# Score products that stream all 128 rows of TensorE instead of 75 or 79

**Trace summary.** How to read it: one execution, slowest core, us unless ns; L and a number is a source line. 1 busy time by engine, 2 the same in 40 slices (tenths; PEclk the granted TensorE clock), 3 DMA queues, 4 the chain that set the end, 5 groups by cost and what they waited for, 6 DMA issues and landing times.

```text
span 1158.0 us, 17670 instructions; the slowest of 8 cores (1144.3 to 1158.0 us)
## 1 busy us (share of the span) xinstructions
PE 938.6 (81%) x6385; PEld 507.5 (44%) x6414; DVE 757.5 (65%) x1234; ACT 659.6 (57%) x1252; POOL 118.5 (10%) x341
## 2 busy tenths in 40 slices
PE   5664987468556877777878887998999999999997
PEld 4442865346333332323433332454555455455453
DVE  0353501233788899999778998656666876786870
ACT  0332221244325685765455787885794786787686
POOL 0110001333434000000000000001100000000000
PEclk9956986656755796877666899798897997999898
DMA  3598700653432011102020211034133233214000
GB/s 100 140 174 222 151 18 1 170 133 94 96 102 73 1 38 38 24 15 70 0 81 1 59 38 39 2 71 112 25 80 70 59 71 77 54 43 102 12 2 6
DMA packets 75096, 77.10 MB, mean 67 GB/s; under 512 B 10139, under 2 KB 66651, under 8 KB 72883
## 3 DMA queue, kind: packets, MB, share of 16 engines
q1 hardware_dynamic: 75010, 75.97, 28.0%
HBM read 51.97 MB, written 23.78 MB: 65 GB/s over the span
## 4 chain that ended last, share of the span: by engine, by line
PE 42%; DVE 18%; DMA 7%; ACT 6%; issue 5%; SPq 3%; POOL 1%; another core or an unknown queue 0%; DVEq 0%; ACTq 0%; POOLq 0%
PE net_psum L1041 11%; PE net_psum L1085 11%; PE net_psum L1060 11%; DVE net_rest L1301 6%; DVE net_top_a L1297 5%; DVE net_top_b L1317 4%; ACT net_probs L1209 4%; DMA k_cross<-net_side_parts 3%; PE net_psum L1068 1%; DVE net_partial L1311 1%; PE net_psum L1167 1%; DMA qs_cross<-net_shift_rows_x 1%; PE net_psum L1158 1%; PE net_psum L1144 1%; PE net_psum L1114 1%
## 5 line engine op out<-in xcount | busy, mean ns | idle before, releaser
L1209 ACT ACTIVATE net_probs<-net_psum,net_exp_bias_plain 128x512 f32<-128x512 f32 (+1 forms) x464 | 283.0, 687 | 63.3 <-PE net_psum L1060 61.3
L1311 DVE TENSOR_REDUCE net_partial<-net_psum 128x1 f32<-128x512 f32 (+1 forms) x416 | 253.6, 664 | 70.9 <-PE net_psum L1041 70.0
L1041 PE MATMUL net_psum<-ks_cross,qs_cross 75*128 75x512 bf16 (+1 forms) x768 | 220.1, 376 | 29.8 <-DVE net_rest L1301 24.8
L1060 PE MATMUL net_psum<-qs_cross,ks_cross 75*128 75x256 bf16 (+1 forms) x1248 | 222.0, 290 | 21.9 <-ACT net_probs L1209 13.7
L1085 PE MATMUL net_psum<-net_probs,net_values_x 128*32 128x256 f32 (+1 forms) x2496 | 186.9, 418 | 14.6 <-ACT net_probs L1209 12.9
L1060 PEld LDWEIGHTS net_psum<-qs_cross,ks_cross 75*128 75x128 bf16 (+1 forms) x1248 | 112.7, 103 | 129.0 <-ACT net_probs L1209 64.7
L1209 ACT ACTIVATE net_probs<-net_psum,net_exp_bias_topk 128x512 f32<-128x512 f32 (+1 forms) x208 | 133.8, 685 | 59.7 <-PE net_psum L1068 42.6
L1196 ACT ACTIVATE net_below<-net_psum 128x512 bf16<-128x512 f32 (+1 forms) x208 | 115.6, 596 | 35.6 <-PE net_psum L1060 35.5
L1297 DVE MAX8 net_top_a<-net_psum 128x8 f32<-128x1601 f32 x64 | 116.7, 1824 | 25.7 <-PE net_psum L1041 25.5
L1041 PEld LDWEIGHTS net_psum<-ks_cross,qs_cross 75*128 75x128 bf16 x768 | 68.5, 105 | 118.7 <-DVE net_partial L1311 34.0
L1317 DVE MAX8 net_top_b<-net_rest 128x8 f32<-128x1601 f32 x64 | 116.9, 1826 | 1.7
(11 more groups left out here) (255 smaller groups left out, 960.7 us busy)
## 6 DMA issues: line engine op xcount, KB each, us to landing
ks_cross<-k_cross SPq DMA_DIRECT2D x72, 300.2 KB
net_values_x<-v_cross SPq DMA_DIRECT2D x6, 864.0 KB
k_cross<-net_side_parts SPq DMA_DIRECT2D x24, 192.0 KB
qs_cross<-q_parts SPq DMA_DIRECT2D x24, 150.0 KB, 7.0
v_cross<-net_side_rows SPq DMA_DIRECT2D x24, 144.0 KB
q_parts<-w_mod_sb SPq DMA_DIRECT2D x15, 192.0 KB, 2.2
q_parts<-w_first_sb SPq DMA_DIRECT2D x15, 192.0 KB, 2.3
qs_self<-q_parts SPq DMA_DIRECT2D x16, 150.0 KB, 3.2
```

What stands on the lines that cost most here:

```text
L1041: last = pe.matmul(out[:, at:at + c1 - c0], qs[l][g][0:rows_q, h, qt * 128:qt * 128 + 128], ks[l][g][0:rows_q, h, c0:c1], start=True, stop ...
L1060: last = pe.matmul(bank("st", l, n, u)[0:p, i * width:(i + 1) * width], ks[l][g][0:rows_q, h, c * 128:c * 128 + p], qs[l][g][0:rows_q, h, ...
L1209: act.activation(probs[0:p, slot["probs", l, n, c][0], q0:q0 + BANK], bank("st", l, n, u)[0:p, :], ACT.Exp, bias=exp_bias["topk" if kind = ...
L1311: dve.tensor_reduce(out, psum[:, first_bank, 0:k * width].rearrange("p (k n) -> p k n", k=k), AX.X, ALU.max, negate=True).then_inc(s_free[ ...
```

**Starting point.**

| | before |
|---|---|
| device time, median of 3 runs | 1164.98 us (1163.15 to 1168.43) |
| profiled execution: its own time, and its span | 1159.9 us, 1158.0 us (slowest core) |
| mean granted TensorE clock of the eight cores | 0.811 to 0.829 |
| busy: PE, DVE, ACT, POOL | 938.6, 757.5, 659.6, 118.5 us |
| DVE busy from 350 to 700 us, 50 us at a time | 42.8, 47.7, 46.9, 47.7, 37.9, 44.1, 48.3: 315.3 us |
| granted clock in the same stretches | 0.60, 0.91, 0.74, 0.77, 0.67, 0.70, 0.90 |
| granted clock, 200 to 350 us, 50 us at a time | 0.60, 0.64, 0.60 |
| weight load of 75 rows (L1060) and of 128 (L1068) | 103 and 104 ns |
| 512-column product of 75 rows (L1041), of 128 (L1068) | 433 and 449 ns |
| chain that ended last: PE, DVE, DMA, ACT | 42%, 18%, 7%, 6% of the span |

**Task.**

```python
# layer 1: attention in shifted windows of 64 tokens, then top-k cross-attention
scores = einsum('bnqhd,bnkhd->bnhqk', q, k) / sqrt(D); attn = softmax(scores)
...
scores = einsum('bqhd,bkhd->bhqk', q, k) / sqrt(D)      # k: 1601 context rows
top_s, top_i = top_k(scores, 16); attn = softmax(top_s) # and the sum over those 16 values
...
# layer 2: full self-attention over 256 tokens, then full cross-attention over 1601 rows
attn = softmax(einsum('bhnd,bhsd->bhns', q, k) * SCALE)
...
# layer 3: full cross-attention over 1601 rows
attn = softmax(einsum('bqhd,bkhd->bhqk', q, k) / sqrt(dh))
out = x_q + (einsum('bhqk,bkhd->bqhd', attn, v) @ Wp + bp)
```

**Patch.** Both kinds of score product take 128 rows of both operands. Rows 64 to 127 of each operand tile are cleared by GpSimd before anything is loaded there, in the phases `evidence` (cross tiles) and `experts` (self tiles), and the sync engine waits for that before its first loads of these tiles. The store of query parts in DRAM gets 4 more rows of zeros, which the full self-attention loads over the window's mask rows of the queries; before, it left these rows out of the product.

```diff
--- before.py
+++ after.py
@@ -28,6 +28,7 @@
 ROW_SHIFT = ROWS_QK
 ROW_MASK = ROW_SHIFT + PARTS
 ROW_END = ROW_MASK + NWIN
+ROWS_ALL, ROW_SPARE = 128, 64
 
 EXP_BIAS = -40.0
 EXP_SPAN = 104.0
@@ -755,7 +756,7 @@
     ks, qs = store["ks"], store["qs"]
     q_parts, k_self, v_self, k_cross, v_cross = dram_of
     NP = len(x_lane.pairs())
-    ROWS_QUERY = {"topk": ROW_MASK, "cross": ROW_MASK, "self": ROW_MASK, "window": ROW_END}
+    rows_kept = {"topk": ROW_MASK, "cross": ROW_MASK, "self": ROW_END, "window": ROW_MASK}
     gate_of = {("s", 0): 0, ("x", 0): 1, ("s", 1): 3, ("x", 1): None, ("x", 2): None}
     w_out = {("s", 0): "so1", ("x", 0): "co1", ("s", 1): "so2", ("x", 1): "co2", ("x", 2): "co3"}
     mod_of = {"qkv1": 0, "q1": 1, "mlp1": 2, "qkv2": 3, "q2": None, "mlp2": 4, "q3": 5}
@@ -899,13 +900,13 @@
                     load_k(sp, ks[l][g], k_cross[layer] if l == "x" else k_self, b, g, store["k_loaded"][l][g])
 
                 def qload(l, n):
-                    a, b, g, _ = lanes[l].steps[n]
+                    a, b, g, kind = lanes[l].steps[n]
                     layer = lanes[l].instances[a][1]
                     if a > 0:
                         sp.wait_ge(st_ready[l], nth("st", l, n - 4, len(lanes[l].units(n - 4)) - 1))
                     names = ("q1", "q2", "q3") if l == "x" else ("qkv1", "qkv2")
                     sp.wait_ge(stored[b], stores_until(b, STAGES.index(names[layer])))
-                    sp.dma_start(qs[l][g][0:ROW_MASK, :, :], q_parts[b, :, HQ * g:HQ * g + HQ, :]
+                    sp.dma_start(qs[l][g][0:rows_kept[kind], :, :], q_parts[b, 0:rows_kept[kind], HQ * g:HQ * g + HQ, :]
                                  ).then_inc(store["q_loaded"][l][g], 16)
 
                 def shift_send(l, n):
@@ -1035,11 +1036,10 @@
                         pe.wait_ge(store["q_loaded"][l][g], 16 * (a + 1))
                     take(pe, "fill", l, n, i)
                     out = psum[:, slot["fill", l, n, i][0]:slot["fill", l, n, i][-1] + 1, :].rearrange("p k n -> p (k n)")
-                    rows_q = ROWS_QUERY[kind]
                     for t, c0, c1, at in lanes[l].fills(n)[i]:
                         h, qt = divmod(t, QT)
-                        last = pe.matmul(out[:, at:at + c1 - c0], qs[l][g][0:rows_q, h, qt * 128:qt * 128 + 128],
-                                         ks[l][g][0:rows_q, h, c0:c1], start=True, stop=True)
+                        last = pe.matmul(out[:, at:at + c1 - c0], qs[l][g][0:ROWS_ALL, h, qt * 128:qt * 128 + 128],
+                                         ks[l][g][0:ROWS_ALL, h, c0:c1], start=True, stop=True)
                     last.then_inc(s_ready[l], 1)
 
                 def shift_turn(l, n):
@@ -1054,11 +1054,11 @@
                     if u == 0:
                         pe.wait_ge(shift_sent[l][n % 2], 16 * (n // 2 + 1))
                     take(pe, "st", l, n, u)
-                    p, rows_q = lanes[l].size[c], ROWS_QUERY[kind]
+                    p = lanes[l].size[c]
                     q0, width = (c * 128, 128) if kind == "window" else (0, T)
                     for i, h in enumerate(heads):
                         last = pe.matmul(bank("st", l, n, u)[0:p, i * width:(i + 1) * width],
-                                         ks[l][g][0:rows_q, h, c * 128:c * 128 + p], qs[l][g][0:rows_q, h, q0:q0 + width],
+                                         ks[l][g][0:ROWS_ALL, h, c * 128:c * 128 + p], qs[l][g][0:ROWS_ALL, h, q0:q0 + width],
                                          start=(i == 0), stop=kind != "topk", skip_group_check=True)
                     last.then_inc(st_ready[l], 1)
 
@@ -1464,7 +1464,7 @@
                        ).then_inc(self.dev_ready, 1)
 
 
-def evidence(nc, tag, X, negative_mean, inverse, cond_sb, probs_out, p, shared, ctx, ctx_turned, nx, ev, weights_ready, load_ahead):
+def evidence(nc, tag, X, negative_mean, inverse, cond_sb, probs_out, p, shared, ctx, ctx_turned, nx, ev, weights_ready, load_ahead, zero_spare):
 
     NCH = (LC + 127) // 128
     FULL = LC // 128
@@ -1540,6 +1540,10 @@
                     sp.dma_start(rows[b][0:size[-1], FULL, :], ctx[b, FULL * 128:LC, :]).then_inc(rows_loaded[b], 16)
                 load_ahead(sp)
 
+            @block.gpsimd
+            def _(pool):
+                zero_spare(pool)
+
             @block.tensor
             def _(pe):
                 for ready, n in weights_ready:
@@ -1733,7 +1737,7 @@
                 work(begin=begin, scores=scores, sum=add_up, turn=turn, route=route)
 
 
-def experts(nc, tag, X, probs, columns, cols, p, shared, nx, ev, weights_ready, load_ahead):
+def experts(nc, tag, X, probs, columns, cols, p, shared, nx, ev, weights_ready, load_ahead, zero_spare):
     E, RB = 3, 2
     NB = E * RB + 1
     with phase(nc, tag) as (sb, ps, sem):
@@ -1907,7 +1915,7 @@
 
     ctx = p["ctx_1024"]
     ctx_turned, ctx_normed = dram("ctx_turned", [B, 128, LC]), dram("ctx_normed", [B, 128, LC])
-    q_parts = dram("q_parts", [B, ROW_MASK, H, T], BF16)
+    q_parts = dram("q_parts", [B, ROW_END, H, T], BF16)
     k_self, v_self = dram("k_self", [B, PARTS * D, H, T], BF16), dram("v_self", [B, T, VW])
     k_cross = [dram(f"k_cross{i}", [B, PARTS * D, H, LC], BF16) for i in range(3)]
     v_cross = [dram(f"v_cross{i}", [B, LC, VW]) for i in range(3)]
@@ -1959,6 +1967,7 @@
         q_loaded_self = [sem(f"q_loaded_self{g}") for g in range(QUADS)]
         k_loaded_self = [sem(f"k_loaded_self{g}") for g in range(QUADS)]
         rows_loaded_cross, rows_loaded_self = sem("rows_loaded_cross"), sem("rows_loaded_self")
+        spare_zero_cross, spare_zero_self = sem("spare_zero_cross"), sem("spare_zero_self")
         vectors_ready = [(vectors_loaded, 3 * 16), (ones_ready, 1)]
         small_ready = [*vectors_ready, (small_loaded, 4 * 16)]
 
@@ -1987,7 +1996,7 @@
                     sp.dma_start(X[:, b * QT:(b + 1) * QT, :], p["x"][b].rearrange("(q p) c -> p q c", p=128)
                                  ).then_inc(x_loaded, 16)
 
-                sp.dma_start(q_parts[:, ROW_SHIFT:ROW_MASK, :, :].rearrange("b r h t -> b r (h t)"), p["zero_rows"]
+                sp.dma_start(q_parts[:, ROW_SHIFT:ROW_END, :, :].rearrange("b r h t -> b r (h t)"), p["zero_rows"]
                              ).then_inc(x_loaded, 16)
 
             @block.vector
@@ -2015,13 +2024,19 @@
                  "turned": [None, ctx_turned, ctx_normed],
                  "spare": [w_sb[group][:, :, :] for group in ("mod", "first")]}
 
+        def zero_rows(pool, tiles, done):
+            for tile in tiles:
+                pool.memset(tile[ROW_SPARE:ROWS_ALL, :, :], 0.0).then_inc(done, 1)
+
         def load_cross_operands(sp):
             load_weights(sp, "rest")
+            sp.wait_ge(spare_zero_cross, 2 * QUADS)
             for g in range(QUADS):
                 sp.dma_start(ks_cross[g][ROW_SHIFT:ROW_MASK, :, :], p["k_rows_cross"]).then_inc(rows_loaded_cross, 16)
                 load_k(sp, ks_cross[g], k_cross[0], 0, g, k_loaded_cross[g])
 
         def load_windows(sp):
+            sp.wait_ge(spare_zero_self, 2 * QUADS)
             for g in range(QUADS):
                 sp.dma_start(ks_self[g][ROW_SHIFT:ROW_MASK, :, :], p["k_rows_cross"][:, :, 0:T]).then_inc(rows_loaded_self, 16)
                 sp.dma_start(ks_self[g][ROW_MASK:ROW_END, :, :], p["k_rows_window"]).then_inc(rows_loaded_self, 16)
@@ -2033,11 +2048,13 @@
             evidence(nc, "evidence", X, negative_mean, inverse, cond_sb, probs,
                      {**{key: w[key] for key in ("Wq", "Wk_t", "Wv")}, **{key: cols[key] for key in ("router_W", "ln_gamma", "ln_beta")},
                       "router_b": rows["router_b"]}, shared, ctx, ctx_turned, nx, ev,
-                     [*ready("first"), (x_loaded, 16 * (B + 1))], load_cross_operands)
+                     [*ready("first"), (x_loaded, 16 * (B + 1))], load_cross_operands,
+                     lambda pool: zero_rows(pool, ks_cross + qs_cross, spare_zero_cross))
             experts(nc, "experts", X, probs, columns, EXPERT_COLS,
                     {**{key: w[key] for key in ("w1", "e_w2", "gate_w2", "out_w")},
                      **{"e_b2": rows["e_b2"], "gate_b2": rows["gate_b2"], "out_b": rows["out_b"]}},
-                    shared, nx, ev, ready("first"), load_windows)
+                    shared, nx, ev, ready("first"), load_windows,
+                    lambda pool: zero_rows(pool, ks_self + qs_self, spare_zero_self))
 
         net(nc, X, gates, columns, w, cols, rows, v_rows, shared, store, (q_parts, k_self, v_self, k_cross, v_cross), x_out,
             ready("rest") + ready("ctx"))
@@ -2103,7 +2120,7 @@
     arrays["ident_f"] = np.eye(128, dtype=np.float32)
     arrays["ident_bf"] = np.eye(128).astype(bf16)
     arrays["neg_ident_bf"] = (-np.eye(128)).astype(bf16)
-    arrays["zero_rows"] = np.zeros((B, PARTS, H * T), bf16)
+    arrays["zero_rows"] = np.zeros((B, ROW_END - ROW_SHIFT, H * T), bf16)
     window = np.arange(T) // WINDOW
```

**Outcome.** The edit cost 1.9% of the run time.

The changed kernel took 1185.87 us (median of 4 runs, 1183.22 to 1188.69) against 1166.47 us of the kernel before beside it: ratio 1.0191, 95% interval 1.0153 to 1.0230. The granted clock rose all the same, from 0.811 to 0.829 over the eight cores to 0.860 to 0.875. The kernel lost time although TensorE ran faster. Some executions, whatever the kernel, have a die at a lower clock and take longer: the ratios leave them out, the medians of the experiments do not, and without them the kernel before took 1165.18 us beside the experiments and the kernel of the third experiment 1128.88 us.

The account below looks back on a forecast made before the run. VectorE sets the pace in the top-k stage with TensorE close behind, TensorE in the two later attentions. Gains of 20, 10 and 5 us sum to 35 us, giving 1130 us, with 1098 to 1162 us holding it 8 times in 10.

Parts of the forecast that it names:

- the clock follows the rows in use: TensorE's granted clock, 1.2 to 2.4 GHz, follows how many array rows work; 128 rows lift it in stages hovering between levels.
- two stretches in which TensorE was busy and stood at 0.50: 190 to 195 us, after many one-row products, and 385 to 390 us, largely on 75-row products: busy TensorE, clock 0.50.
- streaming 128 rows costs TensorE nothing: Score products: weight loads take 103 ns at 75 rows, 104 at 128; 512-column products take 433 and 449 ns.
- 20 us in the top-k stage: 350 to 700 us: 315.3 us of VectorE work takes 330 us at the warm stretch's density, so about 20 us come off.
- 10 ahead of it: 200 to 350 us: clock near 0.61, but waits for ScalarE and loads fill much of it; an estimated 10 us gained.
- 5 in the later attentions: After 750 us: only the seams between stages are cold, so about 5 us gained.
- a stretch at 1.00: 900 to 950 us, taken as an example of the time after 750 us: clock at 1.00 already.
- the clearing costs nothing, on an idle GpSimd: Ahead of the key load: 8 MEMSETs of some 25 us, before a stretch without DMA, counted as nothing.
- a clock that does not look at rows: Strongest way to slower: no gain comes back, the held-up key load collides with later work; 1171 us, chance of slower 0.06.
- A chance of 0.06 for slower: Whole kernel: chance given to a slower result, beside 0.8 for faster and 0.14 for within 0.5%.

Follow-up runs that it names:

- the third experiment: Changed kernel with the self-attention's query load at 80 rows and the cross tiles cleared during the modulation: 1133.57 us over all four runs, ratio 0.9646 to the kernel before.

**Why the prediction was wrong: the sum left out two costs; the gain had the size forecast, but in other stages.**

**The main cause.** The change gives about 34 us through the clock and takes 52 us in two places that have nothing to do with TensorE: 34 us in query loads of 79 rows that go through a single DMA engine, and 18 us in MEMSETs of GpSimd that hold up VectorE. Each was measured alone: with 80 rows in that load the changed kernel took 1151.7 us instead of 1185.9; with the cross tiles cleared in an earlier phase, the modulation, 1167.7 us; with both 1133.6 us, about 3% under the kernel before. The gain was measured with both costs in place: with the products taken back to 75 and 79 rows the changed kernel took 1219.8 us. So 1166.5 + 18 + 34 - 34 = 1184.5 us, beside the 1185.9 us measured.

**That the clock follows the rows in use: right.** The prediction read this from two stretches in which TensorE was busy and stood at 0.50. They made it likely and no more: ahead of the one from 385 to 390 us TensorE had been busy for only 3.47 us of 5 (380 to 385 us, at 0.84). What shows it is the pair of runs: with all else of the change kept, the granted clock was 0.860 to 0.875 over the cores with 128 rows and 0.797 to 0.820 with 75 and 79, and the time 1185.9 and 1219.8 us, 34 us apart. The cleared rows are worth it although they hold nothing but zeros. The Trainium skill, in TensorE: Matmul & The Clock Gate (What's actually happening), says that a monitor sets the clock by how busy the engine has been. The trace agrees only if "busy" is not taken as the time in which products run: on the slowest cores of that pair they ran for 78% of the span at 0.797 with 75 and 79 rows, and for 74% at 0.865 with 128.

**That streaming 128 rows costs TensorE nothing: right.** In two stretches at full clock (900 to 950 us before, 950 to 1000 us after) products of 512 columns took 383 ns with 75 rows and 382 with 128, those of 256 columns 273 and 273, and weight loads 98 and 98 (those of L1060).

**Where the gain lies: 35 us forecast, 34 measured, but in other stages.** The forecast was 20 us in the top-k stage, 10 ahead of it and 5 in the later attentions. Between the two kernels that differ in nothing but the rows of the products the mean over the eight cores was 17.2, 1.1 and 15.1 us; between the kernel before and the changed kernel with loads of 80 rows, 12.9, 1.1 and 13.7 (on core 6: 15.1, 1.8 and 14.8). So the 10 us ahead of the top-k stage were some 9 too many and the 5 us of the later attentions some 9 to 10 too few; that the total fits is in part luck. Ahead of the top-k stage the clock did rise: from 200 to 350 us it was 0.78, 0.68 and 0.66 in the changed kernel and 0.65, 0.56 and 0.64 with 75 and 79 rows. But the part took 90.1 and 89.3 us: TensorE waits there for ScalarE and for loads, 38.0 us ahead of the products of L1167 in the changed kernel and 41.1 in the kernel before. In the top-k stage VectorE soon sets the pace: TensorE's waits for its MATCH_REPLACE8 grew from 24.8 to 36.3 us. For the later attentions the prediction took a stretch at 1.00 as the rule. It was one of several: from 800 to 1100 us the kernel before stood at 0.83, 0.86, 1.00, 0.86, 1.00 and 0.86, and with 128 rows and loads of 80 rows the same six stretches stood at 0.97, 0.93, 1.00, 0.93, 1.00 and 0.93. TensorE is the bound there (busy for 46 to 50 us of 50 in all six before), so a little clock goes a long way.

**That the clearing costs nothing, on an idle GpSimd: the step that failed first, by 18 us.** The prediction put GpSimd's MEMSETs at nothing. Their duration was right (25 us forecast, 25.6 measured), and so was that GpSimd had nothing else to do. But a 128x128 TENSOR_SCALAR of VectorE beside these MEMSETs took 5432 ns instead of 342, as long as one MEMSET of a key tile (5.47 us), and several such operations in a row stand on the path to TensorE's first products of `evidence` (the phase in which the tiles were cleared). The row of them took 20.6 us instead of 2.0, and TensorE's waits there grew from 11.8 to 32.3 us. The prediction looked at the engine that does the new work and at the transfers behind it, not at the engine beside it. The Trainium skill, in SBUF — State Buffer (SBUF: two separate sides), calls the port pair that VectorE and GpSimd share "an exclusive lock, not a bandwidth split", which the loser waits for during the whole instruction. The trace agrees: the COPYs and TENSOR_SCALARs took 4.0 to 5.4 us each and ended with a MEMSET, while BATCH_NORM_STATS2 and, beside MEMSETs in the modulation, an operation that reads PSUM kept their times. That the port pair is the cause rests on this agreement; no run here puts the clearing on another engine.

**The query load of 79 rows: never priced, and the larger loss, 34 us.** The prediction did not mention that the full self-attention now loads 79 rows instead of 75. By bytes it is 5% more. In the trace it runs on one DMA engine of sixteen (share 0.06, 25 GB/s; 158 KB at that rate are 6.3 us), four such loads stand in one queue with key loads between them, the last key loads take 5.72 and 6.56 us to issue instead of 1.2, and each of the two points where the self-attention's tiles are loaded grows, by 15 and 19 us. With one row more, 80, the 34 us were gone. The Trainium skill, in DMA: Bandwidth & Descriptors (Why a DMA increments its semaphore by 16 and not by 1), states that a transfer goes to the largest number of engines up to 16 that divides its outermost dimension on both sides. By that rule 75 rows use 15 engines, 80 use 16, and 79, a prime, one. The trace agrees: while these loads were under way the share of the sixteen engines was 0.61 at 75 rows, 0.06 at 79 and 0.65 at 80.

**The chances.** The strongest way to slower was put as a clock that does not look at rows, at 1171 us. That was the wrong doubt: the clock did follow the rows, and the kernel was slower still. A chance of 0.06 for slower was far too small for a change that adds new work in two places, of which one was priced at nothing and the other not at all.

**What to carry to other kernels.**

When a change adds rows to a transfer, look at the number's divisors before its bytes: here one row of zeros more, 80 for 79, was worth 34 us of 1186. Work put on an idle GpSimd is free only where nothing waits for the VectorE operations that it holds up; 25 us of MEMSETs cost 18 us in one phase and nothing in another. And where TensorE hovers between its two clocks on products that fill part of the array, cleared rows up to 128 can lift it: about 3% of this kernel, once the costs around it were gone.

**What the hardware showed that was not expected.**

- Rows that hold only zeros raise the granted clock just by being streamed: 0.797 to 0.820 with 75 and 79 rows, 0.860 to 0.875 with 128, all else equal.
- The hold-up between GpSimd and VectorE reaches small operations in full: a TENSOR_SCALAR of 128x14 took 5.12 us instead of 0.17 beside a MEMSET of 64x6404, which took 5.39.
- The slowness of a one-engine load shows first in the loads behind it: the 79-row loads took even less time to issue than those of 75 (0.22 against 0.32 us), and the time stands at the key loads after them (5.72 and 6.56 us instead of 1.2).
